# Splitting the recurrent products of an LSTM step into two PSUM banks by pairs of gates

## The chip, the cores and the metric

The kernel runs on one core of a Trainium2 chip. The metric is the device time of one execution in microseconds (us). Four engines matter here: TensorE (PE, with its weight loads shown apart as PEld), VectorE (DVE), ScalarE (ACT), and the DMA queues, one of which brings the instructions themselves to TensorE.

## What is computed

A conditional low-rank block is added to `x` (8 sequences, 512 time steps, 512 features), and the result feeds an LSTM whose output is added again. The second part sets the time, because its steps follow one another:

```python
x = x + _L0_cond_ref(x, cond_1024, ...)       # per token: low rank + GELU + two 512x512 products
xW = jnp.einsum('ntd,dg->ntg', x, Wx) + b
def step(carry, xw_t):
    prev_h, prev_c = carry
    a = xw_t + prev_h @ Wh                    # [8, 512] @ [512, 2048]
    i, f, o = sigmoid(a[:, :3 * Hdim]) in three parts
    g = jnp.tanh(a[:, 3 * Hdim:])
    next_c = f * prev_c + i * g
    next_h = o * jnp.tanh(next_c)
    return ((next_h, next_c), next_h)
x = x + hs
```

## The kernel before

After a preparation (conditioning network, its low-rank matrices, the splitting of `Wh`, and the first 16 time steps of `xW`), the kernel runs 512 time steps, written out in full on every engine: there is no loop in the program of TensorE.

The hidden state of 512 units is held as four chunks of 128 partitions, in two halves `nh` = 0 and 1 of two chunks each. It is kept as three bf16 parts (`h_bits`, 32 columns per chunk), and `Wh` as three bf16 parts too (`wh_parts`, `PARTS` = 3), so that one chunk of the product takes three passes `w`. TensorE is used in four groups of 32 columns (`NG` = 4): each matmul of `recur` (L524) loads 32 weight columns and streams 256 columns of `Wh` (4 gates of 64), and the four `j` go to four column groups of one PSUM bank. I call four such matmuls, one in each column group, a round. `products(c, nh)` (L530) makes three rounds; a step calls it 8 times, so 24 rounds or 96 matmuls. Every matmul instruction of the program is preceded by its own weight load, so a step issues 192 instructions of TensorE for the recurrence.

The order of one step t:

- TensorE waits for `h_ready[0]`, makes 9 rounds with chunks 0 and 1, waits for `h_ready[1]`, makes 6 rounds that finish half 0 (`rec_mm[0]`), then 9 rounds that finish half 1 (`rec_mm[1]`). Behind them it runs one slot of `prep` (L492): 28 fp32 matmuls in most steps, which the hardware runs as 56 with 56 weight loads, for the block of 16 time steps that comes next. In the last 16 steps, which have no block to prepare, `keep_warm` (L519) stands in its place.
- VectorE: `turn_half` (L721) transposes 256 columns of the bank in 32x32 blocks into `xw`, `gate_inputs` (L725) sums the parts, ScalarE applies the tanh (L378), then `products`, `cell`, ScalarE's second tanh (L381), `hidden`, `remainder1`, `remainder2` (L754), which raises `h_ready`. The two halves are interleaved by hand in `step` (L756). A copy of `prep` (L717) stands at the end of half of the steps.

The banks before: `ps_rec[0]` and `ps_rec[1]` hold the two halves, `ps_y` the `mid` matmuls of `prep`, `ps_ada[0]` and `ps_turn` its rank and `x1` matmuls, `ps_prep[0]` and `ps_prep[1]` its `wx` matmuls; `ps_ada[1]` is idle during the steps.

Of the kernel before, what the change touches and what calls it, by code (L numbers as in the profile page):

```python
# [28 lines left out]
P = 128  # L29
# [6 lines left out]
BT = 16  # L36
GATES = 4
PARTS = 3
GROUP = 32
NG = P // GROUP  # L40
WARM = 4
LN_EPS = 1e-5

# [24 lines left out]
def cond_residual_lstm(nc, x, cond, base_up, base_down, ln_gamma, ln_beta, w1, bias1, w2, bias2,  # L68
# [3 lines left out]
    HC = KC // 2  # L72
# [8 lines left out]
    HU = HC * GROUP  # L81
    assert TOK == P and D == 512 and KC == NG and NB % 2 == 0 and PARTS * B <= GROUP

    with ExitStack() as ctx:
# [10 lines left out]
        ident = sb("ident", [P, P])  # L95
# [67 lines left out]
        ps_y = psum("ps_y")  # L163
        ps_ada = [psum("ps_ada0"), psum("ps_ada1")]
        ps_turn = psum("ps_turn")
        ps_mid = ps_y
        rank_x1_banks = ps_ada[0], ps_turn
        first_banks = ps_rec


        cond_loaded, small_loaded, consts_loaded = sem("cond_loaded"), sem("small_loaded"), sem("consts_loaded")
# [143 lines left out]
        @block.scalar  # L315
        def _(act):
            SIG = (GATES - 1) * D
            act.dma_start(ident[:], ident_in).then_inc(consts_loaded, 16)
            act.dma_start(pick[:], pick_in).then_inc(consts_loaded, 16)
            act.dma_start(mask[:], mask_in).then_inc(consts_loaded, 16)  # L320
            act.dma_start(bias2_sb[:], bias2.rearrange("(q c p r) -> p q c r", q=4, c=KC, r=R)).then_inc(consts_loaded, 16)
            act.wait_ge(ln_var, 1)
            nc.scalar.activation(stat[:, 3:4], stat[:, 2:3], ACT.Sqrt).then_inc(ln_root, 1)
            act.wait_ge(vecs_ready, 1)
            act.wait_ge(hid_mm, 1)
            act.wait_ge(cleared, 4)
            for l in range(KC):
                nc.scalar.activation(hid_t[:, l, 0:B], ps_prep[0][:, l * B:l * B + B], ACT.Gelu,
                                     bias=bias1_t[:, l:l + 1]).then_inc(hid_ready, 1)

            act.dma_start(up_raw, base_up.rearrange("(k p) l -> p k l", p=P)).then_inc(up_loaded, 16)
            for k in range(2):
                load_chunk(act, stages[k], wh, k, wh_loaded[k])
            for j in range(NG):
                act.dma_start(down_sb[GROUP * j:GROUP * j + GROUP],
                              base_down[P * j:P * j + P].rearrange("(k u) l -> u k l", u=GROUP)).then_inc(down_loaded, 16)

            def gelu_slot(m16):
                act.wait_ge(prep_mm, m16 + MID_SLOT + 1)
                nc.scalar.activation(mid_t.rearrange("p c t -> p (c t)"), ps_mid[:], ACT.Gelu).then_inc(prep_taken, 1)  # L340


            for k in range(KC):
                if k == KC - 1:
                    gelu_slot(0)
                st = stages[k % 2]
                act.wait_ge(wh_loaded[k % 2], 16 * NG * (k // 2 + 1))
                nc.scalar.mul(st[:, 0:SIG], st[:, 0:SIG], 0.5).then_inc(wh_halved, 1)
                act.wait_ge(wh_halved, k + 1)
                nc.scalar.copy(wh_parts[:, 0, k], st).then_inc(wh_part1, 1)  # L350
                act.wait_ge(wh_rest1, k + 1)
                nc.scalar.copy(wh_parts[:, 1, k], st).then_inc(wh_part2, 1)
                if k >= 1:
                    act.wait_ge(wh_split, k)
                    nxt = k + 1
                    if nxt < KC:
                        load_chunk(act, stages[nxt % 2], wh, nxt, wh_loaded[nxt % 2])
                    else:
                        load_chunk(act, stages[0], wx, 0, wx_loaded[0])
            act.wait_ge(wh_split, KC)  # L360
            load_chunk(act, stages[1], wx, 1, wx_loaded[1])

            act.wait_ge(up_turned, KC)
            for k in range(KC):
                st = stages[k % 2]
                act.wait_ge(wx_loaded[k % 2], 16 * NG * (k // 2 + 1))
                for g in range(GATES):
                    cols = slice(g * D, g * D + D)
                    nc.scalar.mul(by_fold(wx_sb[:, k, cols]), folded(st[:, cols]),
                                  2.0 if g == GATES - 1 else 1.0).then_inc(wx_folded, 1)  # L370
                if k + 2 < KC:
                    act.wait_ge(wx_folded, GATES * (k + 1))
                    load_chunk(act, st, wx, k + 2, wx_loaded[k % 2])

            def step(t, s, prepare):
                for nh in pair:
                    act.wait_ge(inputs_done[nh], t + 1)
                    nc.scalar.activation(gates[nh][:, 0:GATES * HG], inputs[nh], ACT.Tanh,  # L378
                                         scale=0.5).then_inc(gates_done[nh], 1)
                    act.wait_ge(c_done[nh], t + 1)  # L380
                    nc.scalar.activation(tanh_c[nh], gates[nh][:, GATES * HG:], ACT.Tanh,  # L381
                                         scale=0.5).then_inc(tanh_c_done[nh], 1)
                if prepare and s == MID_SLOT:
                    gelu_slot(t - s + BT)

            for t in range(T):
                step(t, t % BT, t < T - BT)
# [3 lines left out]
        def _(pe):  # L391
# [97 lines left out]
                return by_columns(dst, rank_weights[:, cols], rank_rhs, start=False,  # L489
                             stop=(l == KC - 1 or not together))  # L490

            def prep(m16, k, par, banks=rank_x1_banks):  # L492

                ps_rank, ps_x1 = banks
                for unit, i in SLOT[k]:
                    if unit == "u":
                        if i == 0:
                            pe.wait_ge(x_turned, m16 + 16)
                        last = by_columns(ps_rank[:, 0:TOK], rank_columns(2, i), x_t[:, i], start=(i == 0), stop=(i == KC - 1))
                    elif unit == "mid":  # L500
                        last = low_rank_matmul(i, ps_mid, down_sb, x_t, b2_t, u_m, m16 + TAKEN["u"])
                    elif unit == "v":
                        if i == 0:
# [15 lines left out]
            def keep_warm():  # L519

                for _ in range(WARM):
                    nc_mm(ps_mid[:, 0:P], ident[:], ident[:], start=True, stop=True)

            def recur(t):  # L524

                def products(c, nh, first=False, final=False):  # L530
                    for w in range(PARTS):
                        rhs = wh_parts[:, w, c].rearrange("p (g c) -> p g c", g=GATES)
                        for j in range(NG):
                            u0 = P * j + HU * nh
                            last = nc_mm(ps_rec[nh][GROUP * j:GROUP * j + GROUP, 0:GATES * HU],  # L535
                                         h_bits[:, c, :, 1], rhs[:, :, u0:u0 + HU],
                                         start=(first and w == 0), stop=(final and w == PARTS - 1),
                                         tile_position=(0, GROUP * j))
                    return last

                pe.wait_ge(h_ready[0], t + 1)
                products(0, 1, first=True)
                products(0, 0, first=True)
                products(1, 0)
                pe.wait_ge(h_ready[1], t + 1)
                products(2, 0)
                products(3, 0, final=True).then_inc(rec_mm[0], 1)
                products(2, 1)
                products(3, 1)
                products(1, 1, final=True).then_inc(rec_mm[1], 1)  # L550

            def step(t, s, par, prepare):
                recur(t)
# [21 lines left out]
            for k in range(MID_SLOT + 1):  # L575
                prep(0, k, 0, first_banks)
            pe.wait_ge(prep_taken, TAKEN["mid"])
            x1_args = first_banks[1], up_t, mid_t, a1_t, v_m, TAKEN["v"], True
            for l in range(KC):
                for c in range(KC):  # L580
                    low_rank_matmul(l * (KC + 1) + c, *x1_args)
# [19 lines left out]
        def _(dve):  # L601
# [93 lines left out]
                    dve.wait_ge(y_stored, NDMA * t0)  # L695
                nc.vector.transpose(blocks_of_32(y_sb), y_t[par]).then_inc(y_turned, 16)  # L696

            def prep(m16, k, par, banks=rank_x1_banks):

                ps_rank, ps_x1 = banks  # L700
                for unit in FINISHED[k]:
                    if unit == "mid":
                        continue
# [14 lines left out]
                    last.then_inc(prep_taken, BT + 1 - len(UNITS) if unit == UNITS[-1][0] else 1)  # L718


            def turn_half(t, s, par, nh):  # L721
                dve.wait_ge(rec_mm[nh], t + 1)
                nc.vector.transpose(xw[par][:, nh, :, :, s:s + LEAD], ps_rec[nh][:, 0:GATES * HU]).then_inc(turn_done[nh], 1)  # L723

            def gate_inputs(t, s, par, nh):  # L725

                dve.wait_ge(turn_done[nh], t + 1)
                nc.vector.tensor_reduce(inputs[nh].rearrange("p (k b) -> p k b", b=B),  # L728
                                        xw[par][:, nh, :, :, s + 1:s + 1 + LEAD], AX.X, ALU.add).then_inc(inputs_done[nh], 1)

            def products(t, nh):

                dve.wait_ge(gates_done[nh], t + 1)
                g = gates[nh]
                stt(prods[nh], g[:, 0:2 * HG], 1.0, g[:, 3 * HG:5 * HG], ALU.add, ALU.mult).then_inc(prods_done[nh], 1)  # L735
# [20 lines left out]
            def step(t, s, par, prepare, output):  # L756
                if s == 0 and prepare:
                    turn_x(t + BT)
                turn_half(t, s, par, 0)
                gate_inputs(t, s, par, 0)  # L760
                turn_half(t, s, par, 1)
                products(t, 0)
                cell(t, 0)
                gate_inputs(t, s, par, 1)
# [77 lines left out]
```

## Time and profile before

| what | value |
|---|---|
| median of 3 runs | 2570.22 us (2569.73 to 2575.84) |
| the profiled execution | 2566.32 us, its span 2564.4 us |
| mean granted clock of TensorE | 0.99 of 2.4 GHz |
| TensorE busy | 2349.3 us (92%), 78569 matmuls and as many weight loads |
| VectorE busy | 1912.5 us (75%), 8168 instructions |
| ScalarE busy | 533.7 us (21%) |
| one step of the steady part (1204.38 to 1209.02 us) | 4.64 us |

A row of the profile gives an engine, the source line, the operation, what it writes and reads, how often, and its busy time; "idle before" names what ended the idle time of the engine ahead of it. "issue" there means that the engine waited for nothing that the profile shows: no semaphore and no other engine.

### The profile page before, as it was taken

How to read it: one execution, taken by the hardware profiler on the slowest of the kernel's cores; microseconds unless marked ns; L12 is line 12 of the kernel's file. 1: busy time of each engine (PE TensorE's matmuls, PEld its weight loads, DVE VectorE, ACT ScalarE, POOL GpSimd, SP SyncE). 2: the span in 40 equal slices, each digit the busy share in tenths (PEclk: the TensorE clock that was granted, in tenths of full speed). 3: DMA queues.
4: the chain of work that ended last, by engine and by line, in shares of the span. 5: the costliest groups of instructions: out<-in, count | busy, mean ns of one | idle time of the engine just before them, and what ended most of it. 6: DMA issues, size and time to landing. Idle time of an engine off the chain costs nothing. (4 is left out here: it accounts for less than half of the span.)

```text
span 2564.4 us, 168746 instructions
## 1 busy us (share of the span) xinstructions
PE 2349.3 (92%) x78569; PEld 2065.8 (81%) x78569; DVE 1912.5 (75%) x8168; ACT 533.7 (21%) x2115; POOL 33.2 (1%) x12
## 2 busy tenths in 40 slices
PE   5689999999999999999999999999999999999997
PEld 2368888888888888888888888888888888888886
DVE  2138777777877777787777777777777777777776
ACT  2212222222122222222222222222222122222221
POOL 2200000000000000000000000000000000000000
PEclk8889999999999999999999999999999999999999
DMA  9920000000000000000000000000000000000000
GB/s 309 323 91 5 13 13 13 13 13 13 6 12 13 13 13 13 13 6 11 13 13 13 13 13 7 10 13 13 12 13 13 8 9 13 13 12 13 8 8 7
DMA packets 55832, 72.91 MB, mean 28 GB/s; under 512 B 11396, under 2 KB 44368, under 8 KB 54104
## 3 DMA queue, kind: packets, MB, share of 16 engines
q1 hardware_dynamic: 50056, 51.44, 6.6%
q8 instruction: 614, 10.06, 1.7%
q10 hardware_dynamic: 5072, 10.67, 1.7%
q14 instruction: 90, 0.74, 0.1%
HBM read 53.69 MB, written 8.39 MB: 24 GB/s over the span
## 5 line engine op out<-in xcount | busy, mean ns | idle before, releaser
L535 PE MATMUL ps_rec<-wh_parts,h_sb 128*32 128x256 bf16 x49152 | 1463.8, 274 | 143.8 <-DVE h_sb L754 138.7
L535 PEld LDWEIGHTS ps_rec<-wh_parts,h_sb 128*32 128x32 bf16 x49152 | 1224.1, 97 | 375.5 <-DVE h_sb L754 318.4
L723 DVE STREAM_TRANSPOSE xw<-ps_rec 128x256 f32<-128x256 f32 x1024 | 466.9, 456 | 268.7 <-PE ps_rec L535 235.1
L378 ACT ACTIVATE gates<-w_sb 128x64 f32<-128x64 f32 x1024 | 263.3, 257 | 1403.6 <-DVE w_sb L728 1345.2
L474 PE MATMUL ps_prep<-pool_region,wx_sb 128*32 128x128 f32 x16384 | 498.0, 273 | 1.2 <-DVE pool_region L709 0.9
L474 PEld LDWEIGHTS ps_prep<-pool_region,wx_sb 128*32 128x32 f32 x16384 | 450.7, 110 | 3.6 <-issue 1.6
L728 DVE TENSOR_REDUCE w_sb<-xw 128x64 f32<-128x256 f32 x1024 | 426.5, 416 | 17.6
L381 ACT ACTIVATE w_sb<-gates 128x16 f32<-128x16 f32 x1024 | 221.6, 216 | 515.4 <-DVE gates L740 515.4
L745 DVE SCALAR_TENSOR_TENSOR h_sb<-gates,w_sb 128x16 f32<-128x16 f32 x1024 | 196.9, 192 | 144.4 <-ACT w_sb L381 144.4
L750 DVE TENSOR_TENSOR h_sb<-h_sb 128x16 f32<-128x16 f32 x1024 | 196.8, 192 | 34.9
L754 DVE TENSOR_TENSOR h_sb<-h_sb 128x16 f32<-128x16 f32 x1024 | 189.7, 185 | 17.5
L740 DVE SCALAR_TENSOR_TENSOR gates<-w_sb 128x16 f32<-128x16 f32 x1024 | 179.1, 175 | 17.6
L735 DVE SCALAR_TENSOR_TENSOR w_sb<-gates 128x32 f32<-128x32 f32 x1024 | 175.8, 172 | 0.0
L717 DVE TENSOR_TENSOR xw<-ps_prep,vecs_t 128x256 f32<-128x256 f32 x256 | 155.2, 606 | 11.1 <-PE ps_prep L474 11.1
L474 PE MATMUL ps_y<-pool_region,down_sb 128*32 128x128 f32 x4096 | 145.0, 273 | 0.0
L474 PE MATMUL ps_turn<-pool_region,up_t 128*32 128x128 f32 x3968 | 135.4, 273 | 0.0
L474 PEld LDWEIGHTS ps_y<-pool_region,down_sb 128*32 128x32 f32 x4096 | 114.1, 110 | 2.5 <-issue 2.4
L474 PEld LDWEIGHTS ps_turn<-pool_region,up_t 128*32 128x32 f32 x3968 | 110.2, 110 | 0.1
L773 DVE SCALAR_TENSOR_TENSOR w_sb<-h_sb,pool_region 128x32 f32<-128x32 f32 x512 | 105.0, 205 | 0.0
L428 PE MATMUL ps_ada<-w_sb,hid_t 128*32 128x256 f32 x512 | 61.7, 640 | 42.6 <-DMA w_sb<-in_L_cond_W_dram 40.5
L669 DVE COPY ada_row<-ps_ada 128x256 f32<-128x256 f32 x16 | 6.8, 424 | 118.0 <-PE ps_ada L428 118.0
L428 PEld LDWEIGHTS ps_ada<-w_sb,hid_t 128*32 128x32 f32 x512 | 19.1, 134 | 74.9 <-DMA w_sb<-in_L_cond_W_dram 43.2
(94 smaller groups left out, 554.4 us busy)
## 6 DMA issues: line engine op xcount, KB each, us to landing
w_sb<-in_L_cond_W_dram SPq DMA_DIRECT2D x16, 2048.0 KB, 26.2
x_sb<-in_x_dram SPq DMA_DIRECT2D x512, 16.0 KB
out_dram<-w_sb SPq DMA_DIRECT2D x512, 16.0 KB
xw<-in_L_cond_Wh_dram ACTq DMA_DIRECT2D x16, 256.0 KB, 12.4
xw<-in_L_cond_Wx_dram ACTq DMA_DIRECT2D x16, 256.0 KB, 9.3
pool_region<-in_L_cond_W_dram SPq DMA_DIRECT2D x1, 1024.0 KB, 6.4
wx_sb<-in_L_cond_base_up_dram ACTq DMA_DIRECT2D x1, 1024.0 KB, 13.9
down_sb<-in_L_cond_base_down_dram ACTq DMA_DIRECT2D x4, 256.0 KB, 25.1
```

The source lines that it names most:

```text
L378: nc.scalar.activation(gates[nh][:, 0:GATES * HG], inputs[nh], ACT.Tanh, scale=0.5).then_inc(gates_done[nh], 1)
L381: nc.scalar.activation(tanh_c[nh], gates[nh][:, GATES * HG:], ACT.Tanh, scale=0.5).then_inc(tanh_c_done[nh], 1)
L474: last = nc_mm(dst[cols], weights[:, cols], rhs, start=start, stop=stop, tile_position=(0, GROUP * g))
L535: last = nc_mm(ps_rec[nh][GROUP * j:GROUP * j + GROUP, 0:GATES * HU], h_bits[:, c, :, 1], rhs[:, :, u0:u0 + HU], start=(first and w == 0), ...
L717: last = tt(dst, src, bias, ALU.add)
L723: nc.vector.transpose(xw[par][:, nh, :, :, s:s + LEAD], ps_rec[nh][:, 0:GATES * HU]).then_inc(turn_done[nh], 1)
L728: nc.vector.tensor_reduce(inputs[nh].rearrange("p (k b) -> p k b", b=B), xw[par][:, nh, :, :, s + 1:s + 1 + LEAD], AX.X, ALU.add).then_inc ...
L735: stt(prods[nh], g[:, 0:2 * HG], 1.0, g[:, 3 * HG:5 * HG], ALU.add, ALU.mult).then_inc(prods_done[nh], 1)
L740: stt(gates[nh][:, 4 * HG:], prods[nh][:, HG:], 0.5, prods[nh][:, 0:HG], ALU.mult, ALU.add).then_inc(c_done[nh], 1)
L745: stt(h2[nh], by_chunk(gates[nh][:, 2 * HG:3 * HG]), 1.0, by_chunk(tanh_c[nh]), ALU.add, ALU.mult).then_inc(h_full[nh], 1)
L750: tt(rest1[nh], h2[nh], h2_hi[nh], ALU.subtract).then_inc(h_rest[nh], 1)
L754: tt(rest2[nh], rest1[nh], rest1_hi[nh], ALU.subtract).then_inc(h_ready[nh], 1)
```

## The change

A half's four gates are split into two pairs. Each pair gets a bank of its own (`rec_banks`), so a matmul streams 128 columns in place of 256, and there are twice as many. The signal `rec_mm` is given once for each pair, and VectorE transposes each pair by itself (`turn_gates`). The banks `ps_y` and `ps_ada[1]` now belong to the recurrence; `prep` moves to `ps_turn`, `ps_prep[0]` and `ps_prep[1]`, with a wait for the copy of the last block before its `mid` matmuls begin.

```diff
-        ps_mid = ps_y
-        rank_x1_banks = ps_ada[0], ps_turn
-        first_banks = ps_rec
+        rec_banks = (ps_rec[0], ps_y), (ps_rec[1], ps_ada[1])
+
+        first_banks = ps_rec[0], ps_y, ps_rec[1]
+        later_banks = ps_turn, ps_prep[0], ps_prep[1]
...
                     elif unit == "mid":
+                        if i == 0 and m16:
+                            pe.wait_ge(prep_taken, m16)
                         last = low_rank_matmul(i, ps_mid, down_sb, x_t, b2_t, u_m, m16 + TAKEN["u"])
...
-                def products(c, nh, first=False, final=False):
+                def products(c, nh, i, first=False, final=False):
                     for w in range(PARTS):
                         rhs = wh_parts[:, w, c].rearrange("p (g c) -> p g c", g=GATES)
                         for j in range(NG):
                             u0 = P * j + HU * nh
-                            last = nc_mm(ps_rec[nh][GROUP * j:GROUP * j + GROUP, 0:GATES * HU],
-                                         h_bits[:, c, :, 1], rhs[:, :, u0:u0 + HU],
+                            last = nc_mm(rec_banks[nh][i][GROUP * j:GROUP * j + GROUP, 0:PAIR * HU],
+                                         h_bits[:, c, :, 1], rhs[:, PAIR * i:PAIR * i + PAIR, u0:u0 + HU],
                                          start=(first and w == 0), stop=(final and w == PARTS - 1),
                                          tile_position=(0, GROUP * j))
                     return last

                 pe.wait_ge(h_ready[0], t + 1)
-                products(0, 1, first=True)
-                products(0, 0, first=True)
-                products(1, 0)
+                for i in pair:
+                    products(0, 1, i, first=True)
+                    products(0, 0, i, first=True)
+                    products(1, 0, i)
                 pe.wait_ge(h_ready[1], t + 1)
-                products(2, 0)
-                products(3, 0, final=True).then_inc(rec_mm[0], 1)
-                products(2, 1)
-                products(3, 1)
-                products(1, 1, final=True).then_inc(rec_mm[1], 1)
+
+                for i in pair:
+                    products(2, 0, i)
+                    products(3, 0, i, final=True).then_inc(rec_mm[0], 1)
+                for i in pair:
+                    products(1, 1, i)
+                    products(2, 1, i)
+                    products(3, 1, i, final=True).then_inc(rec_mm[1], 1)
...
-            def turn_half(t, s, par, nh):
-                dve.wait_ge(rec_mm[nh], t + 1)
-                nc.vector.transpose(xw[par][:, nh, :, :, s:s + LEAD], ps_rec[nh][:, 0:GATES * HU]).then_inc(turn_done[nh], 1)
+            def turn_gates(t, s, par, nh, i):
+                dve.wait_ge(rec_mm[nh], 2 * t + 1 + i)
+                lo = PAIR * HC * i
+                nc.vector.transpose(xw[par][:, nh, lo:lo + PAIR * HC, :, s:s + LEAD],
+                                    rec_banks[nh][i][:, 0:PAIR * HU]).then_inc(turn_done[nh], 1)
```

On TensorE, in the steady part, one step before is a row of 96 matmuls of 256 columns and the rows of `prep` (here the steps in which a `wx` slot is followed by the rank and `mid` matmuls of a new block). `32x256` is the output of one matmul; weight loads are not listed.

```order
L535 MATMUL ps_rec<-wh_parts,h_sb 32x256 x96
L474 MATMUL ps_prep<-pool_region,wx_sb 32x128 x32
L535 MATMUL ps_rec<-wh_parts,h_sb 32x256 x96
L474 MATMUL ps_ada<-pool_region,ada 32x128 x16
L474 MATMUL ps_y<-pool_region,down_sb 32x128 x8
```

The same place in the changed kernel, one step and its slot of `prep`:

```order
L539 MATMUL ps_rec<-wh_parts,h_sb 32x128 x36
L539 MATMUL ps_ada<-wh_parts,h_sb 32x128 x12
L539 MATMUL ps_y<-wh_parts,h_sb 32x128 x24
L539 MATMUL ps_rec<-wh_parts,h_sb 32x128 x24
L539 MATMUL ps_y<-wh_parts,h_sb 32x128 x24
L539 MATMUL ps_rec<-wh_parts,h_sb 32x128 x36
L539 MATMUL ps_ada<-wh_parts,h_sb 32x128 x36
L476 MATMUL ps_turn<-pool_region,ada 32x128 x16
L476 MATMUL ps_prep<-pool_region,down_sb 32x128 x8
```

Where 96 matmuls stood there are 192, in four banks, and the slot of `prep` behind them keeps its count.

On VectorE, the end of one step and the beginning of the next, before:

```order
L773 SCALAR_TENSOR_TENSOR w_sb<-h_sb,pool_region 128x4x8
L717 TENSOR_TENSOR xw<-ps_prep,vecs_t 128x2x16x8
L723 STREAM_TRANSPOSE xw<-ps_rec 128x64x4
L728 TENSOR_REDUCE w_sb<-xw 128x64
L723 STREAM_TRANSPOSE xw<-ps_rec 128x64x4
L735 SCALAR_TENSOR_TENSOR w_sb<-gates 128x32
```

and in the changed kernel:

```order
L785 SCALAR_TENSOR_TENSOR w_sb<-h_sb,pool_region 128x4x8
L725 TENSOR_TENSOR xw<-ps_prep,vecs_t 128x2x16x8
L732 STREAM_TRANSPOSE xw<-ps_rec 128x32x4
L732 STREAM_TRANSPOSE xw<-ps_y 128x32x4
L738 TENSOR_REDUCE w_sb<-xw 128x64
L732 STREAM_TRANSPOSE xw<-ps_rec 128x32x4
L732 STREAM_TRANSPOSE xw<-ps_ada 128x32x4
L745 SCALAR_TENSOR_TENSOR w_sb<-gates 128x32
```

Each transpose of 256 columns has become two of 128, both ahead of what stood behind the one.

## Rows read from the trace of the kernel before

**Rows 1.** Page, part 5: costliest groups of instructions, columns as explained above.
```profile
L535 PE MATMUL ps_rec<-wh_parts,h_sb 128*32 128x256 bf16 x49152 | 1463.8, 274 | 143.8 <-DVE h_sb L754 138.7
L474 PE MATMUL ps_prep<-pool_region,wx_sb 128*32 128x128 f32 x16384 | 498.0, 273 | 1.2 <-DVE pool_region L709 0.9
L723 DVE STREAM_TRANSPOSE xw<-ps_rec 128x256 f32<-128x256 f32 x1024 | 466.9, 456 | 268.7 <-PE ps_rec L535 235.1
```

**Rows 2.** Timeline of one step: start us, us, engine line op, names, count, [idle before <-releaser].
```profile
1204.38 2.86 PE L535 MATMUL ps_rec<-wh_parts,h_sb 128*32 128x256 bf16 x96 [0.26 <-DVE h_sb L754]
...
1205.41 1.54 PEld L535 LDWEIGHTS ps_rec<-wh_parts,h_sb 128*32 128x32 bf16 x60 [0.15 <-DVE h_sb L754]
1206.31 0.45 DVE L723 STREAM_TRANSPOSE xw<-ps_rec 128x256 f32<-128x256 f32 x1 [0.31 <-PE ps_rec L535]
1206.79 0.42 DVE L728 TENSOR_REDUCE w_sb<-xw 128x64 f32<-128x256 f32 x1
...
1207.07 1.86 PE L474 MATMUL ps_prep<-pool_region,wx_sb 128*32 128x128 f32 x56
1207.25 0.26 ACT L378 ACTIVATE gates<-w_sb 128x64 f32<-128x64 f32 x1 [2.57 <-DVE w_sb L728]
1207.29 0.45 DVE L723 STREAM_TRANSPOSE xw<-ps_rec 128x256 f32<-128x256 f32 x1
1207.66 0.15 DVE L735 SCALAR_TENSOR_TENSOR w_sb<-gates 128x32 f32<-128x32 f32 x1
...
1208.79 0.18 DVE L754 TENSOR_TENSOR h_sb<-h_sb 128x16 f32<-128x16 f32 x1
...
1209.02 0.89 PEld L535 LDWEIGHTS ps_rec<-wh_parts,h_sb 128*32 128x32 bf16 x36 [0.37 <-DVE h_sb L754]
```

**Rows 3.** Page, part 3: the queue of TensorE's instructions, packets, MB, share of 16 engines.
```profile
q8 instruction: 614, 10.06, 1.7%
```

**Rows 4.** Timeline of TensorE's weight loads around the idle stretches ended by "issue".
```profile
89.45 0.87 PEld L474 LDWEIGHTS ps_y<-pool_region,down_sb 128*32 128x32 f32 x32 [2.40 <-issue]
...
95.37 0.22 PEld L474 LDWEIGHTS ps_rec<-pool_region,up_t 128*32 128x32 f32 x8 [1.54 <-issue]
...
1185.23 0.37 PEld L474 LDWEIGHTS ps_prep<-pool_region,wx_sb 128*32 128x32 f32 x15 [0.29 <-issue]
...
2005.31 0.37 PEld L474 LDWEIGHTS ps_prep<-pool_region,wx_sb 128*32 128x32 f32 x15 [0.23 <-issue]
...
2366.53 0.56 PEld L535 LDWEIGHTS ps_rec<-wh_parts,h_sb 128*32 128x32 bf16 x24 [0.19 <-issue]
```

**Rows 5.** Windows between those stretches: us, busy (xcount) PE, PEld, DVE, ACT, POOL, PEclk, DMA, GB/s.
```profile
89.44:94.11 4.67, 3.96 (x128) 3.43 (x128) 0.00 (x0) 2.14 (x3) 0.00 (x0) 1.00 1.02 419
...
1185.22:2005.30 820.08, 772.54 (x26752) 691.88 (x26752) 649.13 (x2784) 171.97 (x715) 0.00 (x0) 1.00 0.05 12
```

**Rows 6.** Windows: the last 256 instructions of TensorE ahead of two of those stretches' ends.
```profile
1181.30:1185.22 3.93, 3.92 (x137) 3.46 (x129) 3.22 (x12) 0.70 (x4) 0.00 (x0) 1.00 0.02 4
...
2362.51:2366.51 4.01, 3.97 (x141) 3.34 (x129) 3.43 (x15) 0.95 (x4) 0.00 (x0) 1.00 0.01 4
```

**Rows 7.** DMA from 1182 to 1186 us: GB/s in 40 slices, and the instructions' queue.
```profile
GB/s 0 0 0 164 0 0 0 0 0 0 0 0 0 0 0 0 0 0 0 0 0 0 0 0 0 0 0 0 0 0 0 0 0 0 0 0 0 0 0 0
...
q8 instruction: 1, 0.02, 2.3%
```

**Rows 8.** The same queue from 2002 to 2006 us.
```profile
q8 instruction: 1, 0.02, 1.4%
```

**Rows 9.** The recurrence's weight loads: ns min/median/max, first and last start, shape.
```profile
L535 PEld LDWEIGHTS ps_rec<-wh_parts,h_sb x49152: 91/97/102, 170.1 to 2553.3; 128*32 128x32 bf16 x200
```

**Rows 10.** The instructions' queue from 0 to 170 us.
```profile
q8 instruction: 12, 0.20, 0.5%
```

**Rows 11.** Timeline: the shortest matmuls in an unbroken row, in the preparation.
```profile
82.36 0.46 PE L569 MATMUL ps_rec<-ident,pool_region 64*128 64x64 f32 x4 [0.21 <-DVE pool_region L786]
```

**Rows 12.** Groups by line and shape: transposes of 512 columns.
```profile
L696 DVE STREAM_TRANSPOSE w_sb<-w_sb 128x512 f32<-128x512 f32 x32 | 22.5, 702 | 0.1
```

**Rows 13.** Windows: the first 30 ns of a step, and the last steps.
```profile
1204.37:1204.40 0.03, 0.03 (x4) 0.03 (x8) 0.03 (x1) 0.00 (x0) 0.00 (x0) 1.00 0.00 0
...
2480.50:2556.50 76.00, 62.81 (x1684) 53.33 (x1676) 55.14 (x252) 15.62 (x67) 0.00 (x0) 1.00 0.03 7
```

More of the change, by code:

```diff
@@ L40 @@
 NG = P // GROUP
+PAIR = GATES // 2
 WARM = 4
@@ L336, in _, with gelu_slot @@
                               base_down[P * j:P * j + P].rearrange("(k u) l -> u k l", u=GROUP)).then_inc(down_loaded, 16)
-            def gelu_slot(m16):
+            def gelu_slot(m16, ps_mid):
                 act.wait_ge(prep_mm, m16 + MID_SLOT + 1)
@@ L344, in _ @@
                 if k == KC - 1:
-                    gelu_slot(0)
+                    gelu_slot(0, first_banks[1])
                 st = stages[k % 2]
@@ L383, in step @@
                 if prepare and s == MID_SLOT:
-                    gelu_slot(t - s + BT)
+                    gelu_slot(t - s + BT, later_banks[1])
             for t in range(T):
@@ L490, in low_rank_matmul, with prep @@
                              stop=(l == KC - 1 or not together))
-            def prep(m16, k, par, banks=rank_x1_banks):
-                ps_rank, ps_x1 = banks
+            def prep(m16, k, par, banks=later_banks):
+                ps_rank, ps_mid, ps_x1 = banks
                 for unit, i in SLOT[k]:
@@ L521, in keep_warm @@
                 for _ in range(WARM):
-                    nc_mm(ps_mid[:, 0:P], ident[:], ident[:], start=True, stop=True)
+                    nc_mm(later_banks[1][:, 0:P], ident[:], ident[:], start=True, stop=True)
             def recur(t):
-                def products(c, nh, first=False, final=False):
+                def products(c, nh, i, first=False, final=False):
                     for w in range(PARTS):
@@ L577, in _ @@
             pe.wait_ge(prep_taken, TAKEN["mid"])
-            x1_args = first_banks[1], up_t, mid_t, a1_t, v_m, TAKEN["v"], True
+            x1_args = first_banks[2], up_t, mid_t, a1_t, v_m, TAKEN["v"], True
             for l in range(KC):
@@ L696, in turn_y, with prep @@
                 nc.vector.transpose(blocks_of_32(y_sb), y_t[par]).then_inc(y_turned, 16)
-            def prep(m16, k, par, banks=rank_x1_banks):
-                ps_rank, ps_x1 = banks
+            def prep(m16, k, par, banks=later_banks):
+                ps_rank, ps_mid, ps_x1 = banks
                 for unit in FINISHED[k]:
@@ L718, in prep @@
                     last.then_inc(prep_taken, BT + 1 - len(UNITS) if unit == UNITS[-1][0] else 1)
[L721 to L723 removed]
+            def turn_gates(t, s, par, nh, i):
[3 more added lines that the diff above has]
+                                    rec_banks[nh][i][:, 0:PAIR * HU]).then_inc(turn_done[nh], 1)
             def gate_inputs(t, s, par, nh):
[L727 removed]
+                dve.wait_ge(turn_done[nh], 2 * t + 2)
                 nc.vector.tensor_reduce(inputs[nh].rearrange("p (k b) -> p k b", b=B),
@@ L758, in step @@
                     turn_x(t + BT)
-                turn_half(t, s, par, 0)
+                turn_gates(t, s, par, 0, 0)
+                turn_gates(t, s, par, 0, 1)
                 gate_inputs(t, s, par, 0)
-                turn_half(t, s, par, 1)
+                turn_gates(t, s, par, 1, 0)
+                turn_gates(t, s, par, 1, 1)
                 products(t, 0)
```

## The prediction

> **What bounds the kernel now.** I read the page's groups first, then the timeline of one step, then TensorE's idle time by what ended it, then the DMA queue that carries its instructions.
>
> The groups [rows 1] show TensorE busy for most of the span, but waiting for L754, VectorE's last operation of a step. The timeline [rows 2] shows why: the steps form a chain. Recurrence starts at 1204.38; the last 6 rounds of half 0 start at 1205.41, and VectorE's transpose begins at 1206.31; then sum (1206.79), tanh (1207.25), `products` (1207.66) and so on until L754 at 1208.79 ends at 1208.97; TensorE starts again at 1209.02. A step is 4.64 us. Inside the chain VectorE has hardly a gap, so its work between 1206.31 and 1208.97 adds up directly. TensorE has nearly as much: 96 matmuls in 2.86 us (0.27 of it the last one's own length [rows 1], so (2.86 - 0.27)/95 = 27.3 ns each, 0.109 us a round) and 56 more in 1.86 us, or 2.62 + 1.53 = 4.15 us of streaming, 0.49 below the step.
>
> There is a third line that the groups don't show: the supply of instructions. The queue brought 614 packets of 10.06 MB, 16,384 bytes each [rows 3]. Between two idle stretches that "issue" ended [rows 4] stand 128 + 128 = 256 instructions, and between two late ones 26,752 + 26,752 = 53,504 = 209 x 256 [rows 5]. So TensorE's program comes in blocks of 256 instructions, one per packet, and five times TensorE stood at a block's first instruction because the block was not there. Three of these are in the steady part, 0.19 to 0.29 us long. Supply is already at its edge, with 304 instructions a step, or 3.9 us a block.
>
> How long does a block take to come? At 1185.23 one was late [rows 4]; its 256 predecessors had begun at 1181.30, 3.93 us before [rows 6]. Its packet began at 1182.3 and took 2.3% of 16 engines in 4 us = 1.47 us [rows 7], until 1183.8, and the first instruction ran 1.4 us later. That splits 3.93 into 1.0 + 1.47 + 1.4. The average packet took 1.7% x 16 x 2564.4 / 614 = 1.14 us [rows 3], giving 1.0 + 1.14 + 1.4 = 3.5 us, which I take. A short packet (1.4% = 0.90 us [rows 8]) gives 3.3. The latest blocks, 3.93 and 4.01 us after their predecessor's first instruction [rows 6], cap it: above 3.9, stalls would be common and not three.
>
> **The change, part by part.**
>
> 1. TensorE, columns. 48 rounds of 128 columns for 24 of 256. If columns alone count, 0.055 us a round and 2.62 us as before. The nearest rows of short matmuls have 0.46 us for 4 [rows 11], less 0.22 for the last one's length, over 3 intervals: 0.079, an upper bound; 48 of them make 3.8 us, and 3.8 + 1.53 = 5.3 us a step. I take 0.055, since four matmuls and eight weight loads start within the first 30 ns of a step [rows 13]: the array accepts them quickly once they are there.
>
> 2. TensorE, instructions. 49,152 more matmuls with 49,152 more weight loads are 98,304 instructions, 384 blocks: 614 + 384 = 998. A step issues 384 + 112 = 496 instructions, 1.94 blocks. At 3.5 us a block that is **6.78 us a step** against 4.64. Two blocks seem to be held, the one in use and the one being fetched; the next is asked for only when TensorE enters the block that has come, so waiting for one never overlaps fetching another. Streaming (4.15 us) then hides under supply. The chain hides too: from the last round of half 0 TensorE still has 144 + 112 = 256 instructions, 3.5 us of supply, while the chain from the transpose to L754's end is 2.66 us [rows 2].
>
> The Trainium skill, "Runtime: NRT & Kernel Launch", section "Instruction fetch mechanics", states the block of 256 instructions and the fetch of the next page during the current one, which the trace bears out; it also gives TensorE room for 2048 instructions and calls fetching hidden. By that the term would be zero. The stalls at multiples of 256 speak for a store that is much smaller.
>
> 3. VectorE. Transposes of 256 columns take 456 ns [rows 1], of 512 columns 702 [rows 12]; 246 ns for 256 columns leave about 210 fixed, and 128 columns come to 333 (bounds: 228, half of 456, and 456). Two instead of one. The first of half 0 can run while TensorE finishes the second pair. The rest lies on the chain: behind the last `rec_mm` of half 0 stood 456 + 420 + 456, less 80 of overlap before `products`; now 333 + 420 + 2 x 333 less 80. That is +87 ns; matmuls that are 53 ns shorter end no earlier, as there are 12 rounds to end instead of 6 in the same time; the gap between the sum and the second transpose that waits for TensorE (1207.21 to 1207.29) shrinks by 30. So +60 ns a step, 31 us in all, if supply were free. Under the supply limit it is hidden by TensorE's waiting.
>
> 4. Banks and the added wait. `prep` keeps its counts. The new wait before `mid` is for a copy that VectorE makes at the head of the step (L717's place), over a microsecond before `prep` starts at 1207.07 [rows 2]. Queued behind it are the slot's matmuls, and behind them the next step; it costs nothing, or, if that copy were late, at most its 0.6 us in each of 31 blocks, 19 us.
>
> **The sum.** Against the profiled execution (span 2564.4, 1.9 outside it, 4 below the median): the first step starts at 170.1 [rows 9], 12 packets come before [rows 10], so 986 blocks x 3.5 = 3451 follow; the end after TensorE's last start at 2553.3 is 11. 170 + 3451 + 11 + 2 = 3634, **3630 us**. With 3.3 us a block 3437, with 3.9 us 4028.
>
> **Rivals.**
>
> A. Two blocks in flight. If a block is asked for as soon as the last instruction of its place has gone, a fetch overlaps the next wait, and two blocks take one wait plus one block's work (4.15/1.94 = 2.1 us): 2.8 us a block, 986 x 2.8 + 183 = 2940 us. For it: nothing excludes it at the present pace. Against: from 89.45 to 95.37 [rows 4] a single block of 256 was all there was, under full DMA load.
>
> B. Issue rate. The 27.3 ns per matmul might be a rate of issue and not of columns. Then 192 x 27.3 = 5.24 + 1.53 = 6.77 us a step; 496 such, 16 last steps of 5.6 us, and 183: 3630 us again. Against it: rows 13. The Trainium skill, "TensorE: Matmul & The Clock Gate", Part 1, states that matmuls never start less than about 25 ns apart; by that figure, an estimate, a step would be 192 x 25 ns + 1.53 us = 6.3 us and the whole 3400. The trace has four starts within 30 ns in different column groups, which speaks against it across groups.
>
> C. The clock. Streaming would fill 4.15 of 6.78 us, 61%. The granted clock is 1.00 in the last steps with TensorE busy 62.8 of 76 us [rows 13]. At 1.2 GHz all through, 2 x 4.15 = 8.3 us a step; half of the time so, 7.5, and 4010 us; all of the time 4390.
>
> D. Supply suffices and the extra transposes stay: 2566 + 31 = 2597 us. The stalls [rows 4] speak against it.
>
> E. Faster: supply suffices and a transpose costs by its columns. The change in VectorE's chain is three new transposes for two old, 3x - 912 ns, so it decides at x = 304 ns; at 228 the second pair's signal of half 1 becomes the latest and about 120 ns remain: 61 us less, 2505 us. Against it: the 512-column row, which has a large fixed part, and again the stalls.
>
> **How the numbers follow.** Supply, one block at a time, 0.50, and B 0.10 at the same time: 0.60 for about 3630 (3400 to 4030). A 0.13 (2850 to 3100), C 0.10 (4010 to 4390), D 0.08, E 0.09. The range takes the first two, A, and the lower half of C: 2850 to 4150, leaving out 0.2. A measurement tells 0.3% from no change: faster 0.09, same 0.02, slower 0.89.
>
> **What would show it.** In the changed profile: idle time of L539's weight loads ended by "issue", hundreds of times, each at a multiple of 256 instructions; about 998 packets of the instructions' queue, evenly 3.5 us apart; rounds of 0.055 us between the stalls; a step near 6.8 us; VectorE busy near 2100 us but idle for far longer. Rounds evenly at 0.109 us without "issue" would be B; a PEclk below 10 tenths, C; packets under 3 us apart, A. The forecast falls if blocks arrive ahead of need at 496 instructions a step.

## The result, and the profile after

The changed kernel takes 3847.64 us (median of 4 runs, 3843.56 to 3857.18), the kernel before 2569.97 us in the same job: **1.497 times as long** (95% interval 1.4945 to 1.4987), 1278 us more. The forecast was 3630 us. Its profiled execution took 3843.56 us.

The page of the changed kernel, in the order of its parts (busy time of each engine; the queue of TensorE's instructions; groups, with idle time before them and what ended it):

```profile
span 3841.6 us, 268074 instructions
...
PE 2556.0 (67%) x127721; PEld 2254.3 (59%) x127721; DVE 2089.7 (54%) x9192; ACT 536.2 (14%) x2115; POOL 33.4 (1%) x12
...
q8 instruction: 997, 16.33, 1.8%
...
L539 PE MATMUL ps_rec<-wh_parts,h_sb 128*32 128x128 bf16 x49152 | 1141.8, 221 | 612.5 <-issue 568.2
L539 PEld LDWEIGHTS ps_rec<-wh_parts,h_sb 128*32 128x32 bf16 x49152 | 869.0, 98 | 768.9 <-issue 653.3
L732 DVE STREAM_TRANSPOSE xw<-ps_rec 128x128 f32<-128x128 f32 x1024 | 326.0, 318 | 927.2 <-PE ps_rec L539 927.1
```

Beside [rows 1] the releaser of TensorE's idle time has changed: it was VectorE's L754, now it is "issue". TensorE is busy for 67% of the span, VectorE for 54%, and VectorE waits for TensorE. The waits of the weight loads in the steps that matter here (engine, names, line, what ended the wait: us in total, times, longest us):

```profile
PEld ps_rec L539 <- issue: 653.3, 487, 2.4
...
PEld ps_ada L539 <- issue: 264.0, 153, 2.2
PEld ps_prep L476 <- issue: 263.2, 156, 2.2
...
PEld ps_rec L539 <- DVE h_sb L764: 115.1, 296, 0.8
...
PEld ps_y L539 <- issue: 119.3, 122, 1.9
...
PEld ps_turn L476 <- issue: 51.4, 31, 2.0
```

The five "issue" rows come to 653.3 + 264.0 + 263.2 + 119.3 + 51.4 = 1351.2 us in 949 waits, 1.42 us each. They stand at multiples of 256 instructions: at so many of the blocks' first loads TensorE had been idle for more than 0.15 us. The kernel before had five at the start of a block [rows 4]. The changed kernel has 997 blocks, so nearly every block is waited for. One of them in the timeline (start us, us, engine line op, names, count, [idle before <-releaser]):

```profile
1500.94 0.12 PEld L539 LDWEIGHTS ps_ada<-wh_parts,h_sb 128*32 128x32 bf16 x7 [0.85 <-issue]
...
1501.35 0.55 PE L539 MATMUL ps_rec<-wh_parts,h_sb 128*32 128x128 bf16 x24
...
1502.47 0.27 PEld L539 LDWEIGHTS ps_ada<-wh_parts,h_sb 128*32 128x32 bf16 x13
...
1503.10 0.26 ACT L380 ACTIVATE gates<-w_sb 128x64 f32<-128x64 f32 x1 [3.32 <-DVE w_sb L738]
1504.96 0.34 PEld L539 LDWEIGHTS ps_ada<-wh_parts,h_sb 128*32 128x32 bf16 x23 [2.22 <-issue]
...
1505.52 0.33 DVE L732 STREAM_TRANSPOSE xw<-ps_ada 128x128 f32<-128x128 f32 x1 [2.23 <-PE ps_ada L539]
...
1508.70 0.45 PEld L539 LDWEIGHTS ps_ada<-wh_parts,h_sb 128*32 128x32 bf16 x12
...
1512.72 0.23 PEld L539 LDWEIGHTS ps_ada<-wh_parts,h_sb 128*32 128x32 bf16 x15 [1.78 <-issue]
```

TensorE breaks off just inside `products(2, 1, 1)`, after 13 loads of a row of 36, with no semaphore to wait for, and goes on 2.22 us later. VectorE's last transpose of the step stands behind it for the same time. Counted off in 128 loads each, blocks begin at 1500.94, 1504.96, 1509.10 and 1512.72. The first and the third of these stretches end in a wait, after 4.02 and 3.62 us. The second, of 4.14 us, ends in none: its granted clock is 0.59, and TensorE itself took that long. Windows (us, busy and count for PE, PEld, DVE, ACT, POOL, granted clock, DMA share, GB/s) of the first of these blocks, of the second, and of the steady part:

```profile
1500.94:1504.90 3.96, 1.97 (x128) 1.79 (x128) 1.44 (x5) 0.26 (x1) 0.00 (x0) 1.00 0.01 4
1504.96:1509.10 4.14, 4.14 (x125) 4.14 (x128) 2.89 (x14) 0.69 (x3) 0.00 (x0) 0.59 0.01 4
200.00:3700.00 3500.00, 2332.45 (x120551) 2090.54 (x120555) 1959.91 (x8655) 476.91 (x1973) 0.00 (x0) 0.99 0.04 9
```

The first block is 128 + 128 instructions, worth 1.97 us of TensorE's time, and lasts 4.02. In the steady part 241,106 instructions, 941.8 blocks, go through in 3500 us: **3.72 us a block**. A step of 496 instructions is 1.94 blocks or 7.20 us, against 4.64 before [rows 2].

The DMA view from 1501 to 1505 us, in 40 slices of 0.1 us, shows the one packet that the wait ending at 1504.96 was for:

```profile
GB/s 0 0 0 0 0 0 0 0 0 0 0 0 0 0 0 0 164 0 0 0 0 0 0 0 0 0 0 0 0 0 0 0 0 0 0 0 0 0 0 0
...
q8 instruction: 1, 0.02, 1.4%
```

It starts between 1502.6 and 1502.7, 1.7 us after the block before it was entered, takes 1.4% x 16 x 4 us = 0.90 us, and its first instruction runs 1.4 us after it has ended: 1.7 + 0.9 + 1.4 = 4.0.

### The profile page after: what moved, and what is told of

Same layout as the page of the kernel before. It is cut to its first block and busy times, and to the rows that moved or that the text cites. A ratio compares the mean times of both kernels' runs of the same rounds, so it can differ in the third digit from the quotient of the medians.

```text
span 3841.6 us, 268074 instructions
## 1 busy us (share of the span) xinstructions
PE 2556.0 (67%) x127721; PEld 2254.3 (59%) x127721; DVE 2089.7 (54%) x9192; ACT 536.2 (14%) x2115; POOL 33.4 (1%) x12
## 5 line engine op out<-in xcount | busy, mean ns | idle before, releaser
L539 PE MATMUL ps_rec<-wh_parts,h_sb 128*32 128x128 bf16 x49152 | 1141.8, 221 | 612.5 <-issue 568.2
L539 PEld LDWEIGHTS ps_rec<-wh_parts,h_sb 128*32 128x32 bf16 x49152 | 869.0, 98 | 768.9 <-issue 653.3
L732 DVE STREAM_TRANSPOSE xw<-ps_rec 128x128 f32<-128x128 f32 x1024 | 326.0, 318 | 927.2 <-PE ps_rec L539 927.1
L539 PE MATMUL ps_ada<-wh_parts,h_sb 128*32 128x128 bf16 x24576 | 609.7, 221 | 237.3 <-issue 237.3
L539 PE MATMUL ps_y<-wh_parts,h_sb 128*32 128x128 bf16 x24576 | 606.1, 220 | 98.0 <-issue 98.0
L539 PEld LDWEIGHTS ps_ada<-wh_parts,h_sb 128*32 128x32 bf16 x24576 | 448.9, 98 | 264.1 <-issue 264.0
L539 PEld LDWEIGHTS ps_y<-wh_parts,h_sb 128*32 128x32 bf16 x24576 | 460.3, 97 | 119.4 <-issue 119.3
L732 DVE STREAM_TRANSPOSE xw<-ps_ada 128x128 f32<-128x128 f32 x512 | 164.6, 322 | 282.4 <-PE ps_ada L539 281.5
L732 DVE STREAM_TRANSPOSE xw<-ps_y 128x128 f32<-128x128 f32 x512 | 164.7, 322 | 57.4 <-PE ps_y L539 51.2
L750 DVE SCALAR_TENSOR_TENSOR gates<-w_sb 128x16 f32<-128x16 f32 x1024 | 178.9, 175 | 17.6
L476 PE MATMUL ps_prep<-pool_region,down_sb 128*32 128x128 f32 x3968 | 161.6, 277 | 33.8 <-issue 33.8
```

The source lines that it names most:

```text
L476: last = nc_mm(dst[cols], weights[:, cols], rhs, start=start, stop=stop, tile_position=(0, GROUP * g))
L539: last = nc_mm(rec_banks[nh][i][GROUP * j:GROUP * j + GROUP, 0:PAIR * HU], h_bits[:, c, :, 1], rhs[:, PAIR * i:PAIR * i + PAIR, u0:u0 + HU ...
L732: nc.vector.transpose(xw[par][:, nh, lo:lo + PAIR * HC, :, s:s + LEAD], rec_banks[nh][i][:, 0:PAIR * HU]).then_inc(turn_done[nh], 1)
L750: stt(gates[nh][:, 4 * HG:], prods[nh][:, HG:], 0.5, prods[nh][:, 0:HG], ALU.mult, ALU.add).then_inc(c_done[nh], 1)
```

## The experiments

The theory is that TensorE's instructions come in blocks of 256, one at a time, some 3.6 us each, and that the time above the chain's 4.64 us a step is this supply. Its rivals: the two transposes and two banks, the shorter matmuls themselves (their rate of issue), and the clock. All ratios are to the kernel before in the same job.

**1. The transposes alone.** The kernel before, with each transpose of 256 columns made in two parts out of the same bank.

```diff
-                nc.vector.transpose(xw[par][:, nh, :, :, s:s + LEAD], ps_rec[nh][:, 0:GATES * HU]).then_inc(turn_done[nh], 1)
+                for i in pair:
+                    lo = GATES // 2 * HC * i
+                    nc.vector.transpose(xw[par][:, nh, lo:lo + GATES // 2 * HC, :, s:s + LEAD],
+                                        ps_rec[nh][:, GATES // 2 * HU * i:GATES // 2 * HU * (i + 1)]).then_inc(turn_done[nh], 1)
...
-                dve.wait_ge(turn_done[nh], t + 1)
+                dve.wait_ge(turn_done[nh], 2 * t + 2)
```

> VectorE's part of the change alone: the matmuls of the kernel before, one bank a half, but each transpose of 256 columns in two of 128. TensorE's instructions stay at 304 a step. Supply theory (the changed kernel waits for blocks of 256 instructions, 3.72 us each): no stalls ended by issue beyond the few of before; the chain grows by twice 2 x 320 - 456 ns less a gap of 80 ns, about 0.29 to 0.37 us a step, so 2720 to 2760 us. Rival, VectorE: if the extra transposes were what made the changed kernel 3848 us, this one would be near it.

Measured: 2601.22 us, ratio 1.0124 (1.0109 to 1.0139). 31 us, not 150 to 190. Its timeline:

```profile
1202.08 0.51 DVE L725 STREAM_TRANSPOSE xw<-ps_rec 128x128 f32<-128x128 f32 x2 [0.31 <-PE ps_rec L535]
1202.63 0.42 DVE L731 TENSOR_REDUCE w_sb<-xw 128x64 f32<-128x256 f32 x1
```

Two transposes back to back take 0.51 us together, not 2 x 0.32, so the pair adds about 0.06 us to the one of [rows 2]. By themselves, in one bank and with free supply, the two extra transposes cost 31 us of the 1278.

**2. The short matmuls alone.** 192 matmuls of 128 columns a step, but in one bank for each half, with the transposes of before; half 1 takes its chunks in the changed kernel's order.

```diff
-                                         h_bits[:, c, :, 1], rhs[:, :, u0:u0 + HU],
+                                         h_bits[:, c, :, 1], rhs[:, 2 * i:2 * i + 2, u0:u0 + HU],
...
-                products(2, 0)
-                products(3, 0, final=True).then_inc(rec_mm[0], 1)
+                for i in pair:
+                    products(2, 0, i)
+                    last = products(3, 0, i, final=True)
+                last.then_inc(rec_mm[0], 1)
```

> TensorE's part alone: twice as many matmuls of 128 columns, both pairs of a half in one bank, and the transposes of before, one a half. 496 instructions a step as in the changed kernel. Supply theory: 1.94 blocks of 3.72 us, 7.2 us a step, 3820 to 3870 us, with about 900 stalls ended by issue. Rival, VectorE or the banks: near 2570 us.

Measured: 3748.66 us, ratio 1.458 (1.4552 to 1.4607). That is under the 3820 to 3870 us expected, but 92% of the loss is there without a second bank and without a second transpose; what the other 99 us are is the question of the last experiment.

**3. Instructions without columns.** The kernel before, with 16 or 32 matmuls of 8 columns behind each step, whose output nobody reads: 32 or 64 instructions more, and next to no streaming.

```diff
+                for n in range(EXTRA):
+                    lo = GROUP * (n % NG)
+                    nc_mm(ps_ada[1][lo:lo + GROUP, 0:8], wh_parts[:, 0, 0, 0:GROUP], wh_parts[:, 0, 0, 0:8],
+                          start=True, stop=True, tile_position=(0, lo))
```

> The kernel before with 16 matmuls of 8 columns more in each step, into an idle bank, behind the recurrence: 32 instructions more, 336 a step, with next to no columns and nobody who waits for them. Supply theory: 1.3125 blocks x 3.72 = 4.88 us a step for 4.64, so 2690 us (2660 to 2720). Rival, a fixed time of 27 ns for each matmul: 0.43 us, less than the 0.49 us that TensorE has to spare in a step: 2570 us. Rival, columns: 2570 us.

> The kernel before with 32 matmuls of 8 columns more in each step: 304 + 64 = 368 instructions, as many as the changed kernel with kept weights (2826 us), but with the columns, banks and transposes of before. Supply theory, now with the 3.61 us a block that the two supply-bound runs measured: 1.4375 x 3.61 = 5.19 us a step, 2570 + 496 x 0.55 = 2840 us (2810 to 2870). Rival, a fixed time of 27 ns a matmul beyond 0.49 us of slack: 0.37 us a step, 2760 us. Rival, columns: 2570 to 2600 us.

Measured: 2611.05 us with 16 (ratio 1.0158, 1.0143 to 1.0174) and 2874.59 with 32 (1.1182, 1.1158 to 1.1206). The first 32 instructions cost 41 us, the second 32 cost 264: a threshold lies near the first dose. The windows of the two, from 200 us on:

```profile
200.00:2500.00 2300.00, 2206.76 (x81401) 1979.46 (x81393) 1785.85 (x7658) 473.03 (x1966) 0.00 (x0) 1.00 0.05 12
```

```profile
200.00:2700.00 2500.00, 2268.60 (x86954) 2061.16 (x86949) 1747.79 (x7465) 460.48 (x1917) 0.00 (x0) 1.00 0.04 11
```

162,794 instructions in 2300 us are 3.62 us a block, 173,903 in 2500 us 3.68. A step with 336 instructions is then 1.3125 x 3.62 = 4.75 us, just over the chain's; my 2690 had taken 3.72 us a block, and treated every block as waited for, while here 259 of the 657 blocks from 200 us on begin after a wait of more than 0.15 us. One with 368 is 1.4375 x 3.68 = 5.29; its time lies 5 us above the range that I gave, with 3.61 us a block. These steps are longer although they stream hardly more columns, and at a clock of 1.00.

**4. The changed kernel with fewer instructions.** The three passes `w` of a chunk use the same 32 weight columns, so only the first of them needs to load them; the matmul of the others is issued by itself. 192 matmuls, 64 loads and 112 other instructions a step.

```diff
-                            last = nc_mm(rec_banks[nh][i][GROUP * j:GROUP * j + GROUP, 0:PAIR * HU],
...
+                            last = nc_mm(*args, **flags) if w == 0 else reusing(nc, *args, **flags)
...
+    return nc.tensor.add_instruction(mybir.InstMatmult(
+        start_tensor_calc=start, stop_tensor_calc=stop, tile_size=(P, GROUP), tile_position=tile_position,
+        ldweights=False, name=f"I-{_FRESH[0]}", engine=mybir.EngineType.PE, ins=[low(rhs), low(lhsT)], outs=[low(out)]))
```

> The changed kernel, but the second and third pass of a chunk use the weights that the first pass loaded: 192 matmuls with 64 weight loads in a step for 192, so 256 + 112 = 368 instructions. Work, banks and transposes are those of the changed kernel. Supply theory: 1.4375 x 3.72 = 5.35 us a step, 2910 to 2950 us. Rival, a fixed time for each matmul or the 128 columns themselves: no gain, 3848 us.

> The changed kernel with its calls ordered so that 28 of 192 weight loads a step remain: 192 + 28 + 112 = 332 instructions, 1.30 blocks of 256. Theory, time follows the number of instructions: at 3.61 us a block supply takes 4.68 us a step, about what the chain takes with split transposes (2601 us in e1_two_turns); with e3_dose16 (336 instructions, 2611 us) as the nearest row I expect 2610 us (2590 to 2635). Rival, the number of matmuls or the four banks cost something by themselves: it stays near e4_kept_weights, 2826 us.

Measured, with 64 loads: 2826.26 us (ratio 1.0999, 1.0983 to 1.1016), under my 2910 to 2950, since a block took 3.61 us and not 3.72. Every matmul of the change is still there, with its columns, banks and transposes, and 128 weight loads a step fewer take away 1021 of 1278 us (922 beside experiment 2, which ran in the same job). The second kernel of this kind orders the calls so that chunks are kept across pairs and halves, 28 loads a step:

```diff
-                for i in pair:
-                    products(0, 1, i, first=True)
-                    products(0, 0, i, first=True)
-                    products(1, 0, i)
+                for i in pair:
+                    products(0, 1, i, first=True, load=i == 0)
+                for i in pair:
+                    products(0, 0, i, first=True, load=False)
+                for i in pair:
+                    products(1, 0, i, load=i == 0)
```

It takes 2625.09 us (1.0216, 1.0198 to 1.0234), 15 us above the 2610 us that I expected and 201 below the other. Both together rule out a rate of matmul issue as the cause. Their pages:

```profile
PE 2416.6 (92%) x127721; PEld 1321.3 (50%) x43753; DVE 2024.9 (77%) x9192; ACT 533.2 (20%) x2115; POOL 33.3 (1%) x12
...
q8 instruction: 670, 10.98, 1.7%
```

for the one with 28 loads (in such kernels the page also shows short idle times of PEld ended by "issue" which are only the places of the missing loads), and for the one with 64:

```profile
q8 instruction: 742, 12.16, 1.7%
```

**5. Half of the change.** Half 0 split in pairs, half 1 whole as before: 400 instructions a step. And the same with weights kept, 292.

```diff
-                for i in pair:
-                    products(0, 1, i, first=True)
...
+                products(0, 1, (0,), first=True)
+                products(0, 0, pair, first=True, load=False)
+                products(1, 0, pair)
...
-                turn_gates(t, s, par, 1, 0)
-                turn_gates(t, s, par, 1, 1)
+                turn_half1(t, s, par)
```

> The change made for half 0 alone; half 1 keeps one bank, 256 columns and one transpose. 144 matmuls and 144 weight loads, 288 + 112 = 400 instructions. Supply theory: 1.5625 x 3.61 = 5.64 us a step, 2570 + 496 x 1.0 = 3070 us (3030 to 3110). Without a supply limit it would be near 2570 us.

> The same, with each chunk's weights loaded once and kept for every matmul that follows with them: 144 matmuls, 36 weight loads, 292 instructions a step, fewer than before. Supply theory: no stalls. What is left is the change's own idea for half 0: the last transpose of half 0 is 320 ns for 456, so the sum starts 0.13 us earlier, but the transpose of half 1 is ready only 0.03 us before VectorE takes it now, so it sets the rest: 2570 us (2550 to 2580). Rival, that the chain has this 0.13 us to give: 2505 us.

Measured: 3112.96 us (1.2091, 1.206 to 1.2122) and 2571.9 (1.0007, 0.9998 to 1.0017). The first is 3 us above the range expected. The same products and transposes cost 21% with all their loads and nothing with 36 of them. The split also gains nothing, and the wait that takes its gain is that of half 1's transpose (L750) for TensorE, in 482 of 512 steps:

```profile
DVE xw L750 <- PE ps_rec L76: 99.4, 482, 0.2
```

The median over the steady steps, from TensorE's start behind `h_ready[1]`: half 0's sum begins after 1.25 us, for 1.39 in the kernel before, but half 1's transpose after 1.88 us, for 1.87, since TensorE is not done with half 1 any sooner. So the split of half 0 works as meant and frees time that nobody can use. Beside the kernel before with kept weights too (experiment 6, same job), the split costs 10 us.

**6. Kept weights in the kernel before.** 28 loads a step in place of 96, which needs half 1 in the order of chunks 3, 2, 1. The second kernel has the order alone.

```diff
+                products(3, 1, load=False)
                 products(2, 1)
-                products(3, 1)
```

> The kernel before with kept weights: 96 matmuls of 256 columns, 28 weight loads, 236 instructions a step, and the chunks of half 1 in the order 3, 2, 1. Supply theory: the kernel before was not bound by supply but for a handful of stalls of 0.2 us, so fewer instructions give nothing: 2566 to 2570 us. Rival, that weight loads cost TensorE time of their own between rounds (0.109 us a round against 256 columns at 2.4 GHz = 0.107): up to 24 x 2 ns a step, of which at most 15 rounds lie on the chain, 15 us less.

> The kernel before with one line moved: in half 1 the products of chunk 3 come ahead of those of chunk 2; every matmul still loads its weights (304 instructions a step). It separates the two edits of e8_before_kept (2562.3 us, ratio 0.9966), which had this order and kept weights. Theory: the order of chunks changes no count and no end of a wait, so 2570 us (2567 to 2573) and the 8 us of e8 belong to the kept weights. Rival: the order does it, then 2562.

Measured: 2562.26 us (0.9966, 0.9953 to 0.9978) with both, and for the order alone 2568.39 beside 2567.37 for the kernel before (1.000, 0.9991 to 1.0009). So the kept weights bring 8 us, and this version beats both kernels, if by little: 470 packets and no supply to wait for still leave the chain of a step. I had expected nothing, 2566 to 2570. Of the 16 ns a step, 13 are seen between TensorE's start behind `h_ready[1]` and the first transpose: 0.879 us in the median, for 0.892 in the kernel before and in that with the order alone. The last matmul starts 1.550 us behind it in all three, so why the transpose can start sooner is not settled; five late blocks [rows 4] don't make 8 us.

**7. The last 99 us.** The changed kernel and that of experiment 2 once more, side by side.

> The changed kernel once more, on the same chip and in turn with e12_short_again. The changed kernel took 3847.6 us and e2_short_matmuls 3748.7, in different jobs: 99 us for the same 997 packets, and the pages give a mean packet of 1.11 us for the one and 1.02 for the other. If that difference belongs to the chip or the job (how fast a packet is read), the two now come out alike, within 20 us. If it belongs to the kernels (the second bank and two more transposes of 0.32 us a step, which stand still while TensorE waits), the 100 us remain. I expect the second, 3840 against 3750, since the kernel before took 2570 in both jobs.

> The same kernel as e2_short_matmuls, beside e11_changed_again: 3750 us if it is the kernel, near 3800 to 3850 if it was the chip.

Measured: 3833.04 us (ratio 1.4918, 1.4873 to 1.4962) and 3833.75 (1.4908, 1.4872 to 1.4945). I had expected a difference that stays; it is gone. The kernel of experiment 2, which took 3748.66 in its first job, took 85 us more here, while the kernel before took 2570 in both. The window of the kernel of experiment 2 in the first job, and then in this one:

```profile
200.00:3700.00 3500.00, 2386.82 (x123871) 2123.93 (x123859) 1859.68 (x7920) 488.39 (x2035) 0.00 (x0) 0.99 0.04 9
```

```profile
200.00:3700.00 3500.00, 2338.83 (x121007) 2084.46 (x121011) 1811.41 (x7708) 475.12 (x1980) 0.00 (x0) 0.99 0.04 9
```

247,730 instructions against 242,018: 3.62 and 3.70 us a block. The time of a block depends on the job (the two jobs had different chips), by some 2%. In one and the same job the second bank, the added wait and two more transposes a step cost nothing that can be measured: 3833.0 us with them, 3833.8 without.

All kernels by what a step issues (blocks from windows like the above; the kernel before from [rows 5], 209 blocks in 820 us):

| instructions a step | kernel | packets | us | us a block |
|---|---|---|---|---|
| 236 | 6, before with kept weights | 470 | 2562 | 5.15 |
| 292 | 5, half 0 kept | 582 | 2572 | 4.16 |
| 304 | before | 614 | 2570 | 3.92 |
| 332 | 4, changed, 28 loads | 670 | 2625 | 3.68 |
| 336 | 3, 16 small matmuls | 678 | 2611 | 3.62 |
| 368 | 4, changed, 64 loads | 742 | 2826 | 3.61 |
| 368 | 3, 32 small matmuls | 742 | 2875 | 3.68 |
| 400 | 5, half 0 | 806 | 3113 | 3.66 |
| 496 | 2, short matmuls, two jobs | 997 | 3749, 3834 | 3.62, 3.70 |
| 496 | changed, two jobs | 997 | 3848, 3833 | 3.72, 3.69 |

Up to 304 instructions a step the time stays within 10 us of 2570; from 332 on a block takes 3.61 to 3.72 us on average. What is left of a spread goes with the job and not with the work: 3.62, 3.62 and 3.61 us in the first (experiment 2, 16 small matmuls, 64 loads), 3.68 and 3.66 in the second (32 small matmuls, experiment 5), 3.68 in the third (28 loads), 3.69 and 3.70 in the last. So the 48 us between the two kernels with 368 instructions, one from the first job and one from the second, need no other cause.

## Why the prediction was right, and where it was off

- **Supply, one block at a time** (0.50 together with its size): right in its mechanism. 949 waits ended by "issue", 997 packets for 998 forecast, and the table's last rows. **The term that was mis-sized is the block: 3.5 us taken, 3.72 measured.** 986 x 0.22 = 217 us, all of the difference between 3630 and 3847.6. It was put together as 1.0 + 1.14 + 1.4 from one late block and a mean packet. The mean packet held (1.8% x 16 x 3841.6 / 997 = 1.11 us) and so did the 1.4; it was the time from entering a block to the start of the next packet that I took from a single case. Over the blocks of the trace that begin and end with a wait, that time runs from 1.03 to 1.84 us, 1.23 on average; 1.0 was its lower edge. The blocks were also forecast evenly 3.5 us apart; they come mostly 3.47, 3.745 or 4.02 us apart, and a step takes 7.2 us for 6.8. The stated bounds of 3.3 to 3.9 us hold the 3.72. And part of it can't be known from one kernel's trace, as the last experiment shows: 85 us lie between two jobs.
- **Columns, 0.055 us a round**: right. The 24 matmuls at 1501.35 take (0.55 - 0.22)/23 = 14.3 ns each, 0.057 us a round. Hence rival B, the rate of issue, falls, and with it the Trainium skill's floor of about 25 ns between matmuls ("TensorE: Matmul & The Clock Gate", Part 1) for matmuls in different column groups. That B gave the same 3630 us was chance; experiment 4 tells them apart.
- **Transposes**: 318 to 322 ns for 333. That experiment 1 measured the 31 us that I had given VectorE for free supply is chance: there both transposes stand behind one signal, and the two take 0.51 us where the forecast added 2 x 0.33. My own expectation there was 150 or more, since it added two single transposes that in truth overlap. No run has the whole change with free supply. Under supply they are hidden, as forecast: experiment 7.
- **Banks and added wait**, 0: right by the same pair.
- **A, two blocks in flight** (2940 us): falls. No starved kernel has a mean block under 3.6 us, and in the changed kernel no packet of the 968 blocks between 200 and 3800 us starts less than 0.47 us after the block before it was entered. Between 1502.7 and the block's first instruction at 1504.96 no second packet is on its way.
- **C, the clock**: it happens, but rarely. The block from 1504.96 has a granted clock of 0.59, so for most of it TensorE ran at 1.2 GHz; TensorE had stood still for 2.2 us before it, and streaming then took all 4.14 us, so that the next block was there in time. Only 31 of the 968 blocks are entered without a wait. Over 3500 us the clock is 0.99: most such idle times don't bring it down.
- **D, supply suffices** (2597) and **E, faster** (2505): fall by the result. E's mechanism is measured free of supply in experiment 5, for half 0 alone: 2571.9, no gain.
- The Trainium skill, "Runtime: NRT & Kernel Launch", section "Instruction fetch mechanics", has the block of 256, which all runs bear out, and room for 2048 instructions with fetching hidden, which none does: at 336 instructions a step it begins to show, at 496 it is a third of the time.

Open: why the request comes 1.03 us after a block is entered in one case and 1.84 in another; where in the chip the difference between jobs arises; what lets the transposes start 13 ns sooner with kept weights; what the whole change would take with free supply.

## What to carry to other kernels

Count TensorE's instructions, weight loads included, in any stretch that is not a loop: here 256 of them could not come faster than every 3.6 to 3.7 us, so a step of 4.64 us had room for some 325, and splitting one matmul in two doubled the count of what it touched. Idle time ended by "issue" at distances that are multiples of 256 instructions is the sign, and a handful of such waits means that the edge is near. The remedy is fewer instructions and not less work: a weight load left out where the columns are already in place is one instruction less, as a matmul would be.

## What the runs showed that I had not expected

- The time of a block depends on the job: 3.62 and 3.70 us for one and the same kernel, 3749 and 3834 us, while the kernel before differs by less than 1 us between these two jobs, and by 3 us over all five.
- The starved blocks don't spread evenly. Over the trace nearly all last one of three values, 3.47, 3.745 or 4.02 us, 0.275 us apart: 321, 354 and 223 of the 941 blocks between 200 and 3700 us. The jobs differ in how often each comes: the kernel of experiment 2 has 510, 340 and 85 of 966 in its first job, and 345, 369 and 202 of 944 in its second.
- Two transposes of 128 columns back to back take 0.51 us, one alone 0.32.
- TensorE runs matmuls without a weight load of their own over four column groups, each group keeping its columns while the others are loaded: 8 us gained in the kernel before, 1021 us in the changed one.
